# A graph-network kernel: DVE's chunk work spread over two units, source places turned later, and the middle part of each flow cast by ScalarE

## What was changed

`owners` of the next chunk moves from the unit of `place` to the unit after it, except where the next chunk comes in the very next unit. The rows of source places are turned two units after DVE's `indices`, and the first three reads of the new span's source rows (`load_src`) are issued together in the third unit from the end, instead of one each from the fifth unit on. The middle bf16 part of every flow is written by a new ScalarE step `mid`, which stands after `copy_tall`; DVE drops its cast, and makes `from_hots` ahead of the last part of the split.

```diff
+                @property
+                def turn_at(self):
+                    return self.index_at if self.first else self.index_at + 2
...
-                    return [(z, m) for (earlier, _, _), (_, z, m) in zip(now, now[1:]) if earlier == u]
+                    return [(z, m) for (earlier, _, _), (at, z, m) in zip(now, now[1:]) if (earlier if at == earlier + 1 else earlier + 1) == u]
...
-                            if u == z.index_at + 1:
+                            if u == z.turn_at + 1:
                                 keep_rows(after)
...
-                            elif not z.first and u >= UNITS - ROW_BUFFERS:
-                                if u == UNITS - ROW_BUFFERS:
+                            elif not z.first and u >= UNITS - 3:
+                                if u == UNITS - 3:
                                     rows_kept(after)
+                                    for n in range(ROW_BUFFERS - 3):
+                                        load_src(after, n)
                                 load_src(after, u - (UNITS - ROW_BUFFERS))
...
-                        elif n == 1:
-                            reach(dve, v_left, j * 2 + 1)
-                            nc.vector.tensor_copy(piece(q, u, 1), left[:, cells, :, :]).then_inc(v_left, 1)
                         else:
-                            reach(dve, v_left, j * 2 + 2)
+                            reach(dve, a_mid, j + 1)
                             nc.vector.tensor_tensor(piece(q, u, 2), left[:, cells, :, :], piece(q, u, 1), ALU.subtract).then_inc(v_split, 1)
...
+                            from_hots(z, u)
                             if u >= 1 or not z.first:
                                 split(*ago(z, u - 1), 1)
-                            if u >= 1 or not z.first:
-                                split(*ago(z, u - 1), 2)
-                            from_hots(z, u)
                             to_hots(z, u)
...
+                    def mid(z, u):
+                        q = (z.k + u) % 2
+                        j = z.s * UNITS + u
+                        here = cells_in(u)
+                        reach(act, v_left, j + 1)
+                        nc.scalar.activation(parts[q][:, 0:here, WINDOW:PLACE].rearrange("p b (d c) -> p b d c", d=2)[:, :, :, D:2 * D],
+                                             left[:, 0:here, :, :], ACT.Copy).then_inc(a_mid, 1)
...
                                 copy_tall(after, 0)
+                            if u >= 1 or not z.first:
+                                mid(*ago(z, u - 1))
...
-                            if not z.last and u == z.index_at:
+                            if not z.last and u == z.turn_at:
                                 copy_turned(after)
...
-                            if not z.last and u == z.index_at:
+                            if not z.last and u == z.turn_at:
                                 turn(after)
```

More of the change, by code:

```diff
@@ L442, in build @@
                 sem(f"pe_{n}", c) for n in ("tall", "hidden", "flow", "summed", "counted", "behind", "level", "near", "turned", "node", "looked"))
-            (a_tall, a_hidden, a_flow, a_counted, a_taken, a_held, a_near, a_turned, a_wide, a_node, a_src) = (
-                sem(f"act_{n}", c) for n in ("tall", "hidden", "flow", "counted", "taken", "held", "near", "turned", "wide", "node", "src"))
+            (a_tall, a_hidden, a_flow, a_counted, a_taken, a_held, a_near, a_turned, a_wide, a_node, a_src, a_mid) = (
+                sem(f"act_{n}", c) for n in ("tall", "hidden", "flow", "counted", "taken", "held", "near", "turned", "wide", "node", "src", "mid"))
             (v_init, v_hot, v_from, v_to, v_split, v_left, v_total, v_own, v_near, v_to_row, v_rank, v_full, v_at, v_new) = (
@@ L885, in _ @@
                     add_bwd(final, UNITS - 2)
-                    for n in range(3):
+                    for n in range(2):
                         split(final, UNITS - 1, n)
@@ L1012, in _ @@
                     final = Span(LAST)
+                    mid(final, UNITS - 1)
                     copy_counts(final, UNITS - 1)
@@ L1215, in _ @@
                     sp.wait_ge(f_out, 3 * DMA)
-            cleared([s_tall, s_hidden, s_flow, s_summed, s_counted, s_behind, s_level, s_near, s_turned, s_node, s_looked, a_src,
+            cleared([s_tall, s_hidden, s_flow, s_summed, s_counted, s_behind, s_level, s_near, s_turned, s_node, s_looked, a_src, a_mid,
                      a_tall, a_hidden, a_flow, a_counted, a_taken, a_held, a_near, a_turned, a_wide, a_node,
```

## The program it belongs to

```python
h = relu(layernorm(x))
x_past, x_future = h[src], h[dst]
flow_fwd = mlp(concat([x_future, x_past, edge_attr]), W1f, b1f, W2f, b2f)
flow_bwd = mlp(concat([x_past, x_future, edge_attr]), W1b, b1b, W2b, b2b)
total = concat([segment_sum(flow_fwd, dst), segment_sum(flow_bwd, src)])
x = x + mlp(total, W1n, b1n, W2n, b2n)
# then three more layers (weighted sum, plain sum, two normalized
# convolutions) with the same src and dst
```

## The kernel as it stood

| what | value |
|---|---|
| time, median of 3 | 10066.76 us |
| profiled execution: time, span | 10072.63 us, 10070.8 us |
| PE busy | 8515.4 us (85%) |
| DVE busy | 6896.9 us (68%) |
| ACT busy | 4452.2 us (44%) |
| POOL busy | 3180.3 us (32%) |
| 2000 to 3000 us: PE, DVE, ACT busy | 924.12, 854.95, 667.93 us |
| the same stretch: granted clock of TensorE | 0.97 of full speed |

### One profiled run, no edit

How to read it: one execution, slowest core, us unless ns; L and a number is a source line. 1 busy time by engine, 2 the same in 40 slices (tenths; PEclk the granted TensorE clock), 3 DMA queues, 4 the chain that set the end, 5 groups by cost and what they waited for, 6 DMA issues and landing times. The chain is left out here.

```text
span 10070.8 us, 292595 instructions
## 1 busy us (share of the span) xinstructions
PE 8515.4 (85%) x92591; PEld 7079.1 (70%) x92591; DVE 6896.9 (68%) x17283; ACT 4452.2 (44%) x10911; POOL 3180.3 (32%) x3133
## 2 busy tenths in 40 slices
PE   1999999999999999999999995577777599698797
PEld 0777777777777777777777773466666599697697
DVE  6888888888888888888888883799999400201100
ACT  0666666666666666666666672122222000000000
POOL 1655555555555555555555540000000000000000
PEclk9999999999999999999999996799999899898799
DMA  5666666666665666566656651233333488685586
GB/s 146 168 167 167 167 164 173 166 164 164 166 166 162 175 164 169 162 167 168 171 164 165 169 137 41 88 115 113 113 114 110 155 295 272 220 295 185 174 295 235
DMA packets 1216587, 1704.02 MB, mean 169 GB/s; under 512 B 397357, under 2 KB 931869, under 8 KB 1212702
## 3 DMA queue, kind: packets, MB, share of 16 engines
q1 hardware_dynamic: 959896, 1472.75, 49.6%
q10 hardware_dynamic: 155458, 135.01, 5.2%
q0 software_dynamic: 100000, 81.80, 2.7%
HBM read 1272.19 MB, written 416.81 MB: 168 GB/s over the span
## 5 line engine op out<-in xcount | busy, mean ns | idle before, releaser
L696 POOL DMA_INDIRECT records<-raw,to_row x3125 | 3179.4, 1017 | 2742.2 <-DVE to_row L745 1885.8
L944 ACT ACTIVATE counted<-p_count 128x512 fp8e4<-128x512 f32 x2401 | 1371.1, 616 | 248.3 <-PE p_count L1110 244.0
L1110 PE MATMUL p_count<-parts,from_hot 128*128 128x256 bf16 x4802 | 1343.7, 280 | 141.3 <-DVE parts L814 131.4
L1092 PE MATMUL p_flow<-w,hidden 128*128 128x64 f32 x9604 | 1379.9, 288 | 69.8 <-ACT hidden L897 17.4
L1092 PEld LDWEIGHTS p_flow<-w,hidden 128*128 128x128 f32 x9604 | 1209.0, 197 | 251.7 <-ACT hidden L897 150.2
L1115 PE MATMUL p_fwd<-parts 128*96 128x272 bf16 x4802 | 1368.3, 286 | 0.0
L1083 PE MATMUL p_hidden<-tall,w_stack 80*128 80x512 f32 (+1 forms) x2450 | 1284.5, 606 | 30.7 <-issue 30.7
L824 DVE TENSOR_TENSOR total<-p_bwd,total 128x388 f32<-128x388 f32 x1225 | 673.4, 550 | 681.7 <-PE p_fwd L1115 644.5
L1114 PE MATMUL p_bwd<-parts,from_hot 128*128 128x113 bf16 x4802 | 1048.9, 218 | 0.1
L1076 PEld LDWEIGHTS p_tall<-identity,rec 128*80 128x80 f32 x4802 | 558.3, 120 | 693.3 <-issue 686.0
L897 ACT ACTIVATE hidden<-p_hidden,b 128x512 f32<-128x512 f32 x1225 | 831.2, 679 | 421.7 <-PE p_hidden L1083 420.1
(11 more groups left out here) (222 smaller groups left out, 14870.5 us busy)
## 6 DMA issues: line engine op xcount, KB each, us to landing
dst_row<-in_dst SPq DMA_DIRECT2D x625, 320.0 KB
l_piece<-counts SPq DMA_DIRECT2D x343, 476.0 KB
l3a_piece<-counts SPq DMA_DIRECT2D x343, 476.0 KB, 4.4
l3b_piece<-counts SPq DMA_DIRECT2D x343, 476.0 KB, 4.4
counts<-counted SPq DMA_DIRECT2D x1176, 136.0 KB
l_src_row<-src_rows SPq DMA_DIRECT2D x343, 448.0 KB, 3.9
src_row<-src_rows SPq DMA_DIRECT2D x1176, 128.0 KB
rec<-records SPq DMA_DIRECT2D x49, 2550.0 KB
```

The source lines that it names most:

```text
L696: nc.gpsimd.indirect_dma_start(out=records[z.k], out_offset=bass.IndirectOffsetOnAxis(ap=to_row[z.k][:, m, t:t + 1], axis=0), in_=raw[r][: ...
L944: nc.scalar.activation(counted[r][:, 2 * n:2 * n + 2, 0:MAIN], p_count[n][:, :].rearrange("p (b w) -> p b w", b=2), ACT.Copy, saturate=Tru ...
L1092: last = nc.tensor.matmul(p_flow[:, i * 2 * D:(i + 1) * 2 * D], hidden[q][:, i * P:(i + 1) * P], w2[:, :], start=False, stop=i == cells_in ...
L1110: counting = nc.tensor.matmul(p_count[i // 2][:, (i % 2) * MAIN:(i % 2 + 1) * MAIN], from_hot[q][:, i, :], parts[q][:, i, 0:MAIN], start=T ...
```

## Measured

Faster: a run takes 4.1% less time than it did.

The kernel after takes 9651.44 us, the median of 4 runs (9643.3 to 9654.71), against 10065.64 us for the kernel before in the same comparison: a ratio of 0.9588, with a 95% interval of 0.9572 to 0.9605. That is 414 us less. The prediction was 9917 us, with 9840 to 10000 as its range.

What follows compares the result with a forecast made beforehand. The prediction took TensorE to bound the stage in which the change acts. Its terms, 149.5 + 40 - 25 - 15, gave about 150 us off, so 9917 us, with 9840 to 10000 as the range.

Steps and rivals of the forecast that it cites:

- All of the wait at the turn comes back, 149.5 us: TensorE's wait for DVE's indices where source places turn, once per span: 149.5 of 172.2 us expected back, turned two units later.
- The gain can only come out of TensorE's idle time: In 2000 to 3000 us TensorE is busy for 924 us; gain can only come from its idle 76 us per thousand.
- The wait for the last bf16 part is worth 129.5 us: TensorE's wait for the last bf16 part of a flow: 129.5 us over 397 units, about 0.33 us each.
- The spread removes DVE's lateness: DVE is late from a unit with both place and owners; spreading them over two units was to remove that.
- ScalarE's cast leaves 0.1 to 0.2 us in some 600 units, 90 us: In units without a chunk, the last part hangs on ScalarE's copies and cast: 90 us of wait replaces 129.5, 40 back.
- Late source rows cost 25 us, and the unit with indices and owners 15: First source rows, read one unit before need, cost 0.5 us a span, 25 us; DVE's indices and owners together another 15.

## Afterwards

### Why the prediction was right in its direction and wrong in its size

The forecast was faster by 150 us; measured are 414. **The main cause is the spread of DVE's chunk work over two units: alone it takes the kernel from 10071.1 to 9769.9 us, 301 us. Second is the later turn, 213 us alone (10077.1 to 9864.1). ScalarE's cast costs 74 us: with everything but the cast the kernel takes 9577.6 us, with it 9651.4.** The turn and the spread together give 500 us, 14 less than the two alone. Take the 74 from them and 426 are left, for 414 measured; the kernel before differs by 11 us between the two comparisons (10077.1 and 10065.6).

What the spread does: with `place` and `owners` in one unit DVE came late, and TensorE stood ahead of the sums in nearly every unit without a chunk. The spread alone cut this wait from 203 to 19 us over the loop.

- *All of the wait at the turn comes back, 149.5 us.* Right: it fell from 172.2 to 29.9 us, 142 us. The reason given, that the indices have long been there two units later, held.
- *The gain can only come out of TensorE's idle time.* This step failed: the clock stood in the sum at nothing, so the stall at the turn was worth its own length only. Behind a stall of 3.12 us TensorE ran at 0.50 of full speed (1.2 instead of 2.4 GHz) for some 7 us, which loses 3.4 us more. Over the whole loop 215 us were lost to the lower clock before (150 of them behind the 48 turns) and 75 after, 140 us that the sum lacked. The proof is a run that kept the turn in its place and filled the stall with 24 products whose result nobody reads: more work, no earlier turn, and yet the loop ended 105 us sooner, with 77 us lost to the clock, 2 of them behind the turns. The page before had the sign of it, a granted clock of 0.97 in a stretch where full speed was to be had. By the Trainium skill, "TensorE: Matmul & The Clock Gate", section "HAM oscillation — how this bites in real kernels", an array that must wait for data again and again is throttled each time and begins the next piece of work slow; the trace agrees, with a slow stretch behind each of the 48 turns.
- *The wait for the last bf16 part is worth 129.5 us.* Wrong: this term was mis-sized. Where nothing is waited for, the first product of the sums starts 0.30 us after the first look-up product ahead of it; in the units without a chunk it started up to 0.45 us later than that, which sums to 203 us over the loop. The recorded idle time begins only at the modelled end of the twelve pipelined look-up products, 0.45 us after their start, and so hides some 0.15 us of each wait. The wait that was to stay, 90 us, was taken from starts and not from recorded idle time; set against 129.5 it left 40 us, where 203 - 79 = 124 came back.
- *The spread removes DVE's lateness.* Right. With the turn and the spread, and no cast on ScalarE, the wait is some 0.04 us in those units, 22 us in all.
- *ScalarE's cast leaves 0.1 to 0.2 us in some 600 units, 90 us.* Right: 0.148 us in the middle of the loop, 79 us in all. But it was booked only as a remainder of a wait. Against DVE's own cast of 281 ns it is a cost of its own, and the change would have been better without it. DVE gave up 281 ns a unit and then waited 0.34 us for ScalarE's 405 ns, between two steps of the same chain (414.8 us in all). It cost 96 us also with `owners` left in place, where DVE was late. In both pairs of runs DVE's `from_hots` moved ahead of the last part together with the cast, and no run tells the two apart.
- *Late source rows cost 25 us, and the unit with indices and owners 15.* Wrong: there was no such cost. The wait for source one-hots fell from 30.1 to 9.2 us, and DVE waited 11.2 us in all for the rows, against 10.1 before. The unit behind the one with indices and owners lasts 4.50 us, as it does where `owners` was not moved.

With the sizes measured, the forecast's sum reads 142 (turn) + 124 (last part) + 140 (clock) + 34 (the look-up products, which a late DVE held up as well, 35 us before and 1 after) = 440 us, less 8 us by which the waits at the loop's jump back grew. That is 432 against the 418 by which the loop got shorter; the 14 us between them stay unplaced.

### What to carry to other kernels

A stall of TensorE of 2 to 3 us cost about twice its length here: stalls of 150, 126 and 115 us in all were followed by 150, 107 and 117 us lost to the clock. Look at the granted clock in windows just after each recurring stall, and count 1 - clock as lost time. Measure a frequent short wait by the distance between starts, against the same distance where nothing is waited for, and not by recorded idle time. Level the load of an engine over the units of the loop before moving work off it. And before moving a step out of the middle of a chain to another engine, set what the first engine will wait for it against what it took itself: here it was 0.34 us of waiting for 0.28 us of work.

### What had not been expected

Useless products made a loop faster: 24 per turn, 2.78 us of work, took 105 us off it, by keeping the clock at 1.00. The same extra instructions gave 105 us back in a later layer with untouched code, through 44 waits of up to 4.4 us (136.6 us, where the kernel before has none) and 90 us more lost to the clock; the queue that brings instructions moved 213 packets there instead of 16. So a time for the whole kernel that says "no difference" can hide two effects of 1%, and each stage has to be timed by itself. The ten waits of up to 4.7 us at the jump back of the unit loop also lower the clock: in the kernel after, 4.36 us of idle time at 3017 us were followed by 0.50 of full speed until past 3036 us, and the stretches behind the ten make up some 54 of the 75 us which it still loses.
